# One-hots and moving operands of an edge product cut from 128 to 72 columns, on one core of Trainium2

## The chip, the cores and the metric

The kernel runs as one program on one core of a Trainium2 chip. The metric is device time in microseconds: the median of the runs, and for a profile the span from its first to its last instruction. Engines are named as the profile names them: PE (TensorE matmul) and PEld (its weight load), DVE (VectorE), ACT (ScalarE), POOL (GpSimd), SP (SyncE, which issues most of the direct DMAs).

## The reference, cut to what matters

A graph layer is followed by a feed-forward layer with eight experts, of which each row takes its best two. There are 3125 nodes of 256 features and 50,000 edges, sorted by destination. The change is in the graph layer's segment sum.

```python
# x is (3125, 256); src, dst, edge_weight are (50000,), sorted by dst
h    = layernorm(x)
agg  = segment_sum(edge_weight[:, None] * (h @ w_nbr)[src], dst, num_segments=3125)
x    = x + agg + h @ w_own + bias
xt   = layernorm(x)                      # then the router: softmax, top 2 of 8 experts
# expert e: y_e = gelu((norm(xt) * ln_g[e] + ln_b[e]) @ W1[e] + b1[e]) @ W2[e] + b2[e]
x    = x + sum over the two best e of weight_e * y_e
```

## The kernel before, in words

**Tiles, groups and chunks.** The nodes lie in 25 tiles of 128 rows (`NT`), with 32 empty rows ahead of them (`FRONT`). The 50,000 edges, padded, make 392 chunks of 128 edges; eight chunks (`CG`) make a group, and there are 49 groups (`NG`). With 16 edges a node on average, a chunk holds the edges of some 8 nodes and a group those of some 64. A group therefore sums into a window of 128 rows that begins 64 rows behind that of the group before: two groups to a tile, with an overlap of half a tile.

**The group product.** For every chunk POOL gathers the 128 source rows of `tab` (the normalised nodes in HBM) into `G` with one indirect DMA (L306). DVE writes the chunk's weighted one-hot `S` (L492): on partition e, the edge's weight stands in the column that is the edge's destination row in the window, and 0 elsewhere. PE then multiplies (L940, function `group`): for both halves of the 256 features it loads 128 columns of `G` as weights and lets `S` move past them, so that `ps_agg` collects features by rows. Each such fp32 product shows in the profile as two pairs of a weight load and a matmul, hence 32 pairs a group and 1568 in all. `G` and `S` are rings of three groups (`RING`, 24 slots). DVE's `add_group` (L569 to L572) adds a window's lower half to the sum of the tile before and puts the upper half into the next one.

**The tables.** `rel` is each edge's destination minus the first row of its group's window (`rel_base`, an iota on POOL). Before the loop the kernel counts the edges whose `rel` lies outside the window; if there is one, a slow path (`If(bad)`) computes the segment sums another way and rebuilds the tables.

**The loop over tiles.** Each engine has its own written order, and semaphores join them. In iteration i PE does: half of group 2i, the transpose of `z` of the tile before (L973), the other half, that tile's logits (L982), a transpose of expert rows (L1001), an expert tile's second layer (L1030), that node tile's ranks (L991, L992), an expert tile's first layer (L1014), the transpose of the tile's own rows (L951), another expert tile's transpose, group 2i+1, a second layer, the products with `w_own` and `w_nbr` (L961, L965) and a first layer. Expert tiles start in iteration 3; after the loop PE goes on with the expert tiles that are left.

POOL's queue is in order as well: four gathers of group 2i, two scatters of routed rows into buckets (L350, which wait for DVE's `place_i`), four gathers, a scatter of finished expert rows into the output (L362, which waits for DVE's `y`), eight gathers of group 2i+1, and one more scatter. A gather of group g waits until the product of group g-3 has freed its slots.

DVE's order has the one-hots laid between the steps of longer chains: eight in `zn_scale_of` (the second layer norm), six ahead of `so_far` (L661) and two behind it in `route` (the router's masks). In the last iterations there are no one-hots left to make.

Of the kernel before, what the change touches and what calls it, by code (L numbers as in the profile page):

```python
# [5 lines left out]
P = 128  # L6
# [3 lines left out]
ALU = mybir.AluOpType  # L10
# [4 lines left out]
FRONT = 32  # L15
CG = 8
# [3 lines left out]
EDGES_A_ROW = 16  # L20
# [3 lines left out]
def gnn_moe(nc, x, src_t, dst_t, wgt_t, w_nbr, w_own, bias, Wr, br, W1x, W2, out):  # L24
# [13 lines left out]
    D = x.shape[1]  # L38
# [12 lines left out]
    NTG = NT // TG  # L51
    BY_ACT = 4
    SLOTS = RING * CG
    Q = 4
    NQ = SLOTS // Q
    LEAD = 3
# [16 lines left out]
    with ctx:  # L73
        def sb(name, cols, dt=F32, parts=P):
            return ctx.enter_context(nc.sbuf_tensor(name, [parts, cols], dt))
# [12 lines left out]
        wx = sb("wx", NW * WX)  # L88
        xg_stage = [wx[:, k * TG * D:(k + 1) * TG * D] for k in range(NTG)]
        G = sb("G", SLOTS * D)  # L90
        S = sb("S", SLOTS * P)
        xs = sb("xs", NT * D)
        hid_t = sb("hid_t", 2 * KH * P)
        dst_row, inside = hid_t[:, 0:NCH], hid_t[:, NCH:2 * NCH]
# [182 lines left out]
        def _(pool):  # L277
# [12 lines left out]
            def iota(to, pattern, base, by_row):  # L290
                pool.iota(to, pattern, base=base, channel_multiplier=by_row,
                          allow_small_or_imprecise_dtypes=True).then_inc(consts_ready, 1)

            iota(iota_f[:, :], [[1, P]], 0, 0)
            iota(rel_base[:, :], [[-(P // 2), NG], [0, CG]], FRONT, 0)
            iota(iota_e[:, :], [[0, 2], [1, E]], 0, 0)
            iota(bucket_at[:, :], [[BUCKET, E]], P, 0)
            iota(node_id[:, :], [[P, NT]], 0, 1)
# [99 lines left out]
        def _(dve):  # L398
# [7 lines left out]
            def after(n):  # L406
                dve.wait_ge(dve_step, n)
# [16 lines left out]
            n = step(dve.tensor_tensor(rel[:, :], dst_sb[:, :], rel_base[:, :], ALU.add))  # L424
            after(n)
            step(dve.tensor_scalar(inside, rel[:, :], 0.0, None, ALU.is_ge))
            after(step(dve.tensor_scalar(dst_row, rel[:, :], float(P), None, ALU.is_lt)))
            after(step(dve.tensor_tensor(inside, inside, dst_row, ALU.mult)))
            after(step(dve.tensor_reduce(n_bad[:, 0:1], inside, AX.X, ALU.add)))
            dve.tensor_scalar(n_bad[:, 1:2], n_bad[:, 0:1], -1.0, float(NCH), ALU.mult, ALU.add).then_inc(edge_tables, 1)  # L430
# [54 lines left out]
            def one_hot(g, k):  # L485
                c = g * CG + k
                if g >= NG:
                    return
                s = c % SLOTS
                if k == 0 and g >= RING:  # L490
                    dve.wait_ge(group_done, g - RING + 1)
                last = dve.tensor_scalar(S[:, s * P:(s + 1) * P], iota_f[:, :], rel[:, c:c + 1], wgt_sb[:, c:c + 1],  # L492
                                         ALU.is_equal, ALU.mult)
                if k == CG - 1:
                    last.then_inc(s_ready, 1)

# [12 lines left out]
            with dve.If(bad):  # L509
                acc = y[:, 0:D]  # L510
                dve.wait_ge(s_ready, RING)
                dve.memset(acc, 0.0).then_inc(r_clear, 1)
                dve.sem_inc(r_added, 1)
                with dve.Fori(0, NT) as w:
                    with dve.Fori(0, NG) as g:
                        dve.wait_ge(r_done, w * NG + g + 1)
                        dve.wait_ge(r_clear, w + 1)
                        for k in range(CG):
                            last = dve.tensor_scalar(S[:, k * P:(k + 1) * P], iota_f[:, :],
                                                     dst_row[:, ds(g * CG + k, 1)], wgt_sb[:, ds(g * CG + k, 1)],  # L520
                                                     ALU.is_equal, ALU.mult)
                        last.then_inc(r_s, 1)
                        dve.wait_ge(r_done, w * NG + g + 2)
                        dve.wait_ge(r_added, w * NG + g + 1)
                        dve.tensor_tensor(acc, acc, ps_x[:, 0, 0:D], ALU.add).then_inc(r_added, 1)
                    dve.wait_ge(r_out, 16 * w + 16)
                    dve.sem_inc(carried, 1)
                    dve.tensor_scalar(dst_row, dst_row, float(-P), None, ALU.add)
                    dve.memset(acc, 0.0).then_inc(r_clear, 1)

                dve.wait_ge(r_clear, NT + 1)
                dve.tensor_scalar(own_place_i[:, 0:1], own_place_i[:, 0:1], 4, None, ALU.arith_shift_right)
                dve.tensor_scalar(own_place_i[:, 1:2], own_place_i[:, 1:2], EDGES_A_ROW - 1, None, ALU.bitwise_and
                                  ).then_inc(r_clear, 1)
                dve.wait_ge(r_clear, NT + 2)
                dve.tensor_copy(own_place[:, :], own_place_i[:, :])
                dve.tensor_scalar(rel[:, :], rel_base[:, :], 0.0, None, ALU.mult)
                dve.tensor_scalar(wgt_sb[:, :], rel_base[:, :], 0.0, None, ALU.mult).then_inc(r_clear, 1)
                dve.wait_ge(r_clear, NT + 3)
                rel_k = rel[:, :].rearrange("p (g k) -> p g k", k=CG)  # L540
                for k in range(CG):
                    last = dve.tensor_scalar(rel_k[:, :, k], rel_k[:, :, k], own_place[:, 0:1],
                                             float(FRONT + k * (P // EDGES_A_ROW)), ALU.add, ALU.add)
                dve.tensor_scalar(wgt_sb[:, :], wgt_sb[:, :], own_place[:, 1:2], 0.0, ALU.add, ALU.is_equal
                                  ).then_inc(r_clear, 1)
                dve.wait_ge(r_clear, NT + 4)
                dve.tensor_tensor(inside, rel[:, :], rel_base[:, :], ALU.subtract).then_inc(r_clear, 1)
                dve.wait_ge(r_clear, NT + 5)
                dve.tensor_scalar(idx[:, :], inside, float(FRONT), None, ALU.add).then_inc(r_tab, 1)
                dve.wait_ge(r_tab, 1)  # L550
                for c in range(SLOTS):
                    last = dve.tensor_scalar(S[:, c * P:(c + 1) * P], iota_f[:, :], rel[:, c:c + 1], wgt_sb[:, c:c + 1],
                                             ALU.is_equal, ALU.mult)
                last.then_inc(r_s, 1)

            def add_group(g):
# [345 lines left out]
        def _(pe):  # L902
# [24 lines left out]
            def group(g, part=range(CG)):  # L927
                for k in part:
                    c = g * CG + k
                    s = c % SLOTS  # L930
                    if g < RING:
                        pe.wait_ge(raw_ready, g + 1)
                    elif c % Q == 0:
                        pe.wait_ge(gathered[c // Q % NQ], 16 * Q * (c // SLOTS + 1))
                    if k == 0:
                        pe.wait_ge(s_ready, g + 1)
                        if g >= 2:
                            pe.wait_ge(group_added, g - 1)
                    for d in range(KD):
                        last = pe.matmul(ps_agg[:, g % 2, d * P:(d + 1) * P], G[:, s * D + d * P:s * D + (d + 1) * P],  # L940
                                         S[:, s * P:(s + 1) * P], start=(k == 0 and d == 0),
                                         stop=(k == CG - 1), skip_group_check=True)
                if CG - 1 in part:
                    last.then_inc(group_done, 1)
# [188 lines left out]
```

## Time and profile before

| what | us |
|---|---|
| median of 3 runs | 787.96 (787.26 to 788.04) |
| profiled execution | 788.4 |
| its span | 786.5 |
| PE busy, PEld busy | 678.9, 642.8 |
| POOL busy | 521.3 |
| DVE busy, ACT busy | 465.8, 250.5 |
| mean granted TensorE clock | 0.957 of full |

Busy shares are averages over stages with different limits, and PE's ends are modelled, so none of these rows says by itself what sets the time. The 1.9 us between the span and the profiled execution's own time lie around the program. A granted clock of 1.0 is 2.4 GHz and 0.5 is 1.2 GHz.

### The profile page before, as it was taken

What the parts mean: (1) busy time and instruction counts of PE and PEld (TensorE: products, weight loads), DVE (VectorE), ACT (ScalarE), POOL (GpSimd) and SP (SyncE); (2) the same over time, 40 slices, a digit from 0 to 9 for tenths busy, and PEclk for the clock granted to TensorE, in tenths of its full rate; (3) what the DMA queues carried; (4) which work ended last, traced back from release to release, by engine and by line L of the source; (5) the groups of instructions that cost most, each with busy time, mean ns of one, the idle gap of its engine ahead of it and who ended that gap; (6) DMA issues with size and microseconds to landing.
All of it is one profiled execution on the core that took longest, in us unless ns stands there. A gap on an engine that the chain in (4) does not pass through costs nothing. (4 is left out here: it accounts for less than half of the span.)

```text
span 786.5 us, 16038 instructions
## 1 busy us (share of the span) xinstructions
PE 678.9 (86%) x4820; PEld 642.8 (82%) x4820; DVE 465.8 (59%) x2552; ACT 250.5 (32%) x756; POOL 521.3 (66%) x524
## 2 busy tenths in 40 slices
PE   0346679999989999998999999999899989999991
PEld 0346579999889998987998998889898988899990
DVE  7746766556755775565568555855575556774010
ACT  3731122333222423241333333333323242333440
POOL 7643777777777777777777777777777776221220
PEclk9968879999999999998999999999999999999996
DMA  9995666766575667566666766576567565566630
GB/s 293 343 266 220 234 228 189 239 198 205 177 242 164 216 201 238 174 193 216 189 208 179 242 217 183 177 242 208 160 211 240 174 189 193 168 197 192 219 82 11
DMA packets 59082, 159.50 MB, mean 203 GB/s; under 512 B 10928, under 2 KB 36784, under 8 KB 50928
## 3 DMA queue, kind: packets, MB, share of 16 engines
q1 hardware_dynamic: 29856, 93.17, 34.5%
q0 software_dynamic: 29136, 65.23, 30.3%
q8 instruction: 45, 0.74, 0.4%
q14 instruction: 45, 0.37, 0.1%
HBM read 136.80 MB, written 21.56 MB: 201 GB/s over the span
## 5 line engine op out<-in xcount | busy, mean ns | idle before, releaser
L306 POOL DMA_INDIRECT G<-tab,idx x368 | 355.3, 966 | 122.0 <-issue 110.9
L940 PE MATMUL ps_agg<-S,G 128*128 128x128 f32 x1568 | 203.3, 289 | 53.4 <-DMA G<-tab,idx 30.3
L940 PEld LDWEIGHTS ps_agg<-S,G 128*128 128x128 f32 x1568 | 195.2, 204 | 58.2 <-DMA G<-tab,idx 34.9
L860 ACT ACTIVATE hid_t<-ps_h,wx 128x128 f32<-128x128 f32 x440 | 125.8, 368 | 345.1 <-PE ps_h L1014 345.1
L1014 PE MATMUL ps_h<-xe_t,wx 128*128 128x128 f32 x1760 | 209.6, 278 | 0.0
L1014 PEld LDWEIGHTS ps_h<-xe_t,wx 128*128 128x128 f32 x1760 | 205.9, 194 | 1.7
L1030 PE MATMUL ps_o<-w_sb,hid_t 128*128 x880 | 201.3, 382 | 0.1
L1030 PEld LDWEIGHTS ps_o<-w_sb,hid_t 128*128 128x128 f32 x880 | 164.6, 192 | 20.9 <-issue 0.3
L362 POOL DMA_INDIRECT out<-y,y_idx x55 | 89.1, 1620 | 82.7 <-DVE y L727 59.5
L492 DVE TENSOR_SCALAR S<-iota_f,rel,wgt_sb 128x128 f32<-128x128 f32 x392 | 130.0, 362 | 0.0
L724 DVE TENSOR_TENSOR y<-ps_o,wx 128x256 f32<-128x256 f32 x55 | 23.4, 425 | 133.8 <-PE ps_o L1030 128.9
L569 DVE TENSOR_TENSOR agg<-agg,ps_agg 128x128 f32<-128x128 f32 x48 | 13.8, 287 | 118.6 <-PE ps_agg L940 118.5
L350 POOL DMA_INDIRECT buckets<-zrow,place_i x50 | 49.8, 995 | 37.8 <-DVE place_i L688 23.5
L848 ACT ACTIVATE xe_t<-ps_t,wx 128x128 f32<-128x128 f32 x110 | 45.1, 471 | 84.9 <-PE ps_t L1001 84.9
L592 DVE TENSOR_SCALAR root<-root,vs 128x1 f32<-128x1 f32 x150 | 40.8, 272 | 3.0
L831 ACT ACTIVATE zrow<-z,nmr,root 128x256 f32<-128x256 f32 x50 | 27.2, 594 | 7.6 <-DVE nmr L629 7.6
L306 POOL DMA_INDIRECT G<-x,idx x24 | 23.5, 980 | 7.2 <-issue 6.9
L596 DVE SCALAR_TENSOR_TENSOR root<-root 128x1 f32<-128x1 f32 x150 | 24.2, 162 | 5.2
L965 PE MATMUL ps_x<-wnbr_sb,agg 128*128 128x256 f32 x100 | 25.7, 379 | 0.0
L961 PE MATMUL ps_x<-wown_sb,own_t 128*128 128x256 f32 x100 | 25.7, 379 | 0.0
L824 ACT ACTIVATE z_t<-ps_z 128x256 f32<-128x256 f32 x25 | 9.6, 385 | 49.5 <-PE ps_z L973 48.7
L727 DVE TENSOR_SCALAR y<-y,xe,is_new 128x256 f32<-128x256 f32 x55 | 23.6, 429 | 0.0
(118 smaller groups left out, 573.9 us busy)
## 6 DMA issues: line engine op xcount, KB each, us to landing
wx<-W1x SPq DMA_DIRECT2D x55, 1158.0 KB, 6.3
w_sb<-W SPq DMA_DIRECT2D x8, 1024.0 KB, 10.9
xe<-buckets SPq DMA_DIRECT2D x55, 129.0 KB
G<-tab,idx POOLq DMA_INDIRECT x368
xs<-x SPq DMA_DIRECT2D x5, 640.0 KB, 9.8
tab<-wx SPq DMA_DIRECT2D x5, 640.0 KB, 7.0
out<-xs SPq DMA_DIRECT2D x25, 128.0 KB
buckets<-pad SPq DMA_DIRECT2D x8, 129.0 KB, 8.4
```

What stands on the lines that cost most here:

```text
L306: pool.indirect_dma_start(out=to, out_offset=None, in_=rows, in_offset=bass.IndirectOffsetOnAxis(ap=at, axis=0)).then_inc(done, 16)
L350: pool.indirect_dma_start(out=buckets, out_offset=bass.IndirectOffsetOnAxis(ap=place_i[:, 2 * b + k:2 * b + k + 1], axis=0), in_=zrow[:, ( ...
L362: pool.indirect_dma_start(out=out, out_offset=bass.IndirectOffsetOnAxis(ap=y_idx[:, k:k + 1], axis=0), in_=y[:, k * D:(k + 1) * D], in_off ...
L492: last = dve.tensor_scalar(S[:, s * P:(s + 1) * P], iota_f[:, :], rel[:, c:c + 1], wgt_sb[:, c:c + 1], ALU.is_equal, ALU.mult)
L592: n = step(dve.tensor_scalar(r[:, 4:5], r[:, j + 1:j + 2], r[:, j + 1:j + 2], v[:, j + 1:j + 2], ALU.mult, ALU.mult))
L831: last = act.activation(zrow_v[:, t % 2, k, 0:D], z[:, :], ACT.Identity, bias=nmr[:, :], scale=root[:, 8 + 5:8 + 6])
L848: last = act.activation(xe_t[:, (k * KD + d) * P:(k * KD + d + 1) * P], ps_t[:, 0, d * P:(d + 1) * P], ACT.Identity, bias=wx[:, w * WX + A ...
L860: act.activation(hid_t[:, (k * KH + j) * P:(k * KH + j + 1) * P], ps_h[:, j // 4, j % 4 * P:(j % 4 + 1) * P], ACT.Gelu, bias=wx[:, w * WX ...
L940: last = pe.matmul(ps_agg[:, g % 2, d * P:(d + 1) * P], G[:, s * D + d * P:s * D + (d + 1) * P], S[:, s * P:(s + 1) * P], start=(k == 0 an ...
L961: pe.matmul(ps_x[:, 0, 0:D], own_t[:, d * P:(d + 1) * P], wown_sb[:, d * D:(d + 1) * D], start=(d == 0), stop=False)
L1014: last = pe.matmul(ps_h[:, j // 4, j % 4 * P:(j % 4 + 1) * P], wx[:, at:at + P], xe_t[:, (k * KD + d) * P:(k * KD + d + 1) * P], start=(d ...
L1030: last = pe.matmul(ps_o[:, 0, 0:D], hid_t[:, (k * KH + j) * P:(k * KH + j + 1) * P], w2_sb[:, ds(e * (KH * D) + j * D, D)], start=(j == 0) ...
```

## The change

Each chunk gets its own 72 of the group's 128 rows: chunk k's window begins 8·k rows into the group's window (`AHEAD`), and is 72 rows long (`SPAN`), so that chunk 7 ends at row 128. The one-hot of a chunk is 72 columns wide, the moving operand of its products too, and their output lands at an offset of 8·k columns of the feature half in `ps_agg`. `rel_base` steps by 8 from chunk to chunk, and the count of edges outside is against 72 rows. The number of instructions in the main path stays what it was; in the slow path seven small ones go.

```diff
+    AHEAD = P // 2 // CG
+    SPAN = P - (CG - 1) * AHEAD
...
-        S = sb("S", SLOTS * P)
+        S = sb("S", SLOTS * SPAN)
...
-            iota(rel_base[:, :], [[-(P // 2), NG], [0, CG]], FRONT, 0)
+            iota(rel_base[:, :], [[-(P // 2), NG], [-AHEAD, CG]], FRONT, 0)
...
-            after(step(dve.tensor_scalar(dst_row, rel[:, :], float(P), None, ALU.is_lt)))
+            after(step(dve.tensor_scalar(dst_row, rel[:, :], float(SPAN), None, ALU.is_lt)))
...
-                last = dve.tensor_scalar(S[:, s * P:(s + 1) * P], iota_f[:, :], rel[:, c:c + 1], wgt_sb[:, c:c + 1],
-                                         ALU.is_equal, ALU.mult)
+                last = dve.tensor_scalar(S[:, s * SPAN:(s + 1) * SPAN], iota_f[:, 0:SPAN], rel[:, c:c + 1],
+                                         wgt_sb[:, c:c + 1], ALU.is_equal, ALU.mult)
...
-                        last = pe.matmul(ps_agg[:, g % 2, d * P:(d + 1) * P], G[:, s * D + d * P:s * D + (d + 1) * P],
-                                         S[:, s * P:(s + 1) * P], start=(k == 0 and d == 0),
+                        at = d * P + k * AHEAD
+                        last = pe.matmul(ps_agg[:, g % 2, at:at + SPAN], G[:, s * D + d * P:s * D + (d + 1) * P],
+                                         S[:, s * SPAN:(s + 1) * SPAN], start=(k == 0 and d == 0),
                                          stop=(k == CG - 1), skip_group_check=True)
```

## Rows read from the trace of the kernel before

**Rows 1.** Waits of POOL, 200 to 630 us: us in total, times, longest.

```profile
POOL G L306 <- issue: 78.0, 256, 0.3
POOL buckets L350 <- issue: 9.8, 32, 0.3
```

**Rows 2.** Timeline of POOL: start us, length us, then what; idle before it in brackets.

```profile
69.99 1.00 POOL L350 DMA_INDIRECT buckets<-zrow,place_i  x1 [9.89 <-DVE place_i L688]
...
301.67 1.01 POOL L350 DMA_INDIRECT buckets<-zrow,place_i  x1 [0.30 <-issue]
...
328.49 1.01 POOL L350 DMA_INDIRECT buckets<-zrow,place_i  x1 [0.30 <-issue]
...
664.27 1.00 POOL L350 DMA_INDIRECT buckets<-zrow,place_i  x1 [4.67 <-DVE place_i L688]
```

**Rows 3.** Timeline of PE in one iteration of the loop.

```profile
313.33 2.05 PE L940 MATMUL ps_agg<-S,G 128*128 128x128 f32 x16 [1.89 <-DMA G<-tab,idx]
...
315.83 3.62 PE L1030 MATMUL ps_o<-w_sb,hid_t 128*128 x16
319.29 0.29 PE L991 MATMUL ps_x<-so_far,ones 128*128 128x16 f32 x2
```

**Rows 4.** Timeline of DVE in the same iteration.

```profile
320.96 0.21 DVE L688 CAST place_i<-place_f 128x2 int32<-128x2 f32 x1
```

**Rows 5.** Timeline of PEld, merged loads: at full clock, then at half.

```profile
314.88 0.30 PEld L940 LDWEIGHTS ps_agg<-S,G 128*128 128x128 f32 x2
315.11 0.53 PEld L982 LDWEIGHTS ps_x<-wr_sb,z_t 128*128 128x128 f32 x4
...
340.82 1.08 PEld L940 LDWEIGHTS ps_agg<-S,G 128*128 128x128 f32 x9
...
370.88 0.76 PEld L940 LDWEIGHTS ps_agg<-S,G 128*128 128x128 f32 x3
371.52 0.97 PEld L982 LDWEIGHTS ps_x<-wr_sb,z_t 128*128 128x128 f32 x4
```

**Rows 6.** Timeline of PE at the head of the kernel.

```profile
49.87 5.22 PE L940 MATMUL ps_agg<-S,G 128*128 128x128 f32 x32
54.93 1.03 PE L961 MATMUL ps_x<-wown_sb,own_t 128*128 128x256 f32 x4
...
56.66 1.95 PE L940 MATMUL ps_agg<-S,G 128*128 128x128 f32 x16
...
87.16 0.61 PE L991 MATMUL ps_x<-so_far,ones 128*128 128x16 f32 x2 [4.23 <-DVE so_far L661]
...
88.50 6.33 PE L940 MATMUL ps_agg<-S,G 128*128 128x128 f32 x32
```

**Rows 7.** PE in stretches: us, busy (instructions), granted clock, DMA share, GB/s.

```profile
52.00:54.00 2.00, 2.00 (x15) 0.76 1.03 404
...
92.00:94.00 2.00, 2.00 (x12) 0.52 0.98 283
```

**Rows 8.** Timeline of DVE at the head.

```profile
64.60 0.28 DVE L569 TENSOR_TENSOR agg<-agg,ps_agg 128x128 f32<-128x128 f32 x1
...
69.54 0.17 DVE L688 CAST place_i<-place_f 128x2 int32<-128x2 f32 x1
```

**Rows 9.** Groups by line on DVE: busy us, mean ns, idle before.

```profile
L492 DVE TENSOR_SCALAR S<-iota_f,rel,wgt_sb 128x128 f32<-128x128 f32 x392 | 130.0, 362 | 0.0
...
L727 DVE TENSOR_SCALAR y<-y,xe,is_new 128x256 f32<-128x256 f32 x55 | 23.6, 429 | 0.0
```

**Rows 10.** Timeline of PE: a half-clock spell in the loop, then the tail.

```profile
368.15 3.78 PE L940 MATMUL ps_agg<-S,G 128*128 128x128 f32 x16 [3.20 <-DMA G<-tab,idx]
...
376.82 0.29 PE L991 MATMUL ps_x<-so_far,ones 128*128 128x16 f32 x2
...
635.03 2.05 PE L940 MATMUL ps_agg<-S,G 128*128 128x128 f32 x16 [2.15 <-DMA G<-tab,idx]
...
659.44 0.61 PE L982 MATMUL ps_x<-wr_sb,z_t 128*128 128x8 f32 x4 [0.85 <-ACT z_t L824]
```

More of the change, by code:

```diff
@@ L539, in _ @@
                 dve.wait_ge(r_clear, NT + 3)
[L540 to L543, printed above, removed]
+                dve.tensor_scalar(rel[:, :], rel[:, :], own_place[:, 0:1], float(FRONT), ALU.add, ALU.add)
                 dve.tensor_scalar(wgt_sb[:, :], wgt_sb[:, :], own_place[:, 1:2], 0.0, ALU.add, ALU.is_equal
@@ L551, in _ @@
                 for c in range(SLOTS):
-                    last = dve.tensor_scalar(S[:, c * P:(c + 1) * P], iota_f[:, :], rel[:, c:c + 1], wgt_sb[:, c:c + 1],
-                                             ALU.is_equal, ALU.mult)
+                    last = dve.tensor_scalar(S[:, c * SPAN:(c + 1) * SPAN], iota_f[:, 0:SPAN], rel[:, c:c + 1],
+                                             wgt_sb[:, c:c + 1], ALU.is_equal, ALU.mult)
                 last.then_inc(r_s, 1)
```

## The prediction

> **What bounds the kernel now.** PE is the busiest engine, so I read first who waits for whom, beginning with POOL. Between 200 and 630 us POOL has no wait to speak of: what stands before its gathers is 0.3 us of issue each time, and no engine is named as late [rows 1]. Its timeline shows the borders of that state: it waits 9.89 us for DVE's `place_i` of tile 0, starts at 69.99, and from there goes on without a wait until it runs dry before 664.27, that is at 659.60 [rows 2]. So for 590 of 786 us the time is set by POOL's own list of 16 gathers, two bucket scatters and two output scatters an iteration, which takes about 26.8 us (the bucket scatter at 328.49 follows the one at 301.67 [rows 2]). PE is the one that waits in this loop, for instance 1.89 us before the second half of a group [rows 3]. Its work fits into POOL's period with some 2 us to spare.
>
> How late may PE become before POOL feels it? The tightest line that I find runs from a gather's landing over half a group, logits, a second layer and ranks to DVE's `place_i`, done at 320.96 + 0.21 = 321.17 [rows 4], while POOL comes for it at 328.49 - 0.30 = 328.19 [rows 2]: 7.0 us of slack.
>
> Three places are left where PE or DVE can move the end: the head, up to POOL's start at 69.99; the loop, only beyond 7.0 us of lateness; and the tail, from the last gathers on, where the chain that ended last is PE nearly throughout.
>
> **What a narrower product costs on PE.** The pace of the products is the interval between weight loads. At full clock nine loads of a group take 1.08 us and two take 0.30, so a step is 0.78/7 = 0.111 us [rows 5]. The logits load as many weights but move only 8 columns; four loads take 0.53, two 0.30: 0.115 us a step. At half clock the fourth load adds 0.97 - 0.76 = 0.21 us in the logits, and a group's three loads take 0.76 - 0.33 = 0.43 for two steps, which is 0.215 (0.33 is one load: 0.97 less three steps of 0.21) [rows 5]. With 8 moving columns or with 128 the step is the same: the load of 128 weight columns sets it. The change narrows the moving side alone, and 72 lies between 8 and 128. I take 0 gain a pair. The upper bound is what the moving columns would be worth if they did set the pace: a 256-column step is (3.62 - 0.38)/15 = 0.216 us, with 0.38 as the length of one [rows 3], so 0.105 us for 128 columns and 0.046 for 56.
>
> The Trainium skill has a rule that says otherwise. "TensorE: Matmul & The Clock Gate", Part 3, The mechanism, says that a weight load overlaps with matmuls in flight only where their row groups differ. All loads here use all rows, so by that rule load and stream would add up, and a pair would lose its 56 columns. This trace disagrees: 120 fewer columns in the logits shorten the step not at all.
>
> **What it costs on the clock.** What does fall is how many columns PE moves per unit of time in these products: 72 per load interval where it was 128. The clock of this trace falls and rises with what PE does. At the head PE had idled while ACT normalised rows, and starts group 1 at 49.87 at half clock [rows 6]. The stretch from 52 to 54 us has a mean of 0.76, so full clock came after 48% of it, near 52.96: 3.1 us of 128-wide products brought it back [rows 7]. Later, PE begins at 87.16 with ranks (16 and 8 columns wide) and transposes and enters the 128-wide products at 88.50 [rows 6]. There the stretch 92 to 94 has a mean of 0.52, so the rise came near 93.92 [rows 7], 6.8 us after work began and 5.4 after the wide products did. Narrow work that kept the weight loads busy has not brought the clock back there. I conclude that 72-wide products, though their loads follow as densely, restore the clock badly and guard it less well around a wait. The count of such cases is small, so this is the weakest step.
>
> **The sum.** It is made against the profiled execution, 788.4 (span 786.5 and 1.9 around it).
>
> Head, group 1: 32 pairs at half clock throughout are 32 x 0.2135 = 6.83 us; they took 54.93 - 49.87 = 5.06 [rows 6]. That is +1.8. Lower bound 0, if the clock rises as before.
>
> Head, products of tile 0: eight 256-wide ones took 56.66 - 54.93 = 1.73 us at full clock [rows 6]. If the clock has not risen by then, they take up to 3.46. Wide work needed 3.1 us to restore it, so nearly all runs slow: +1.5 (bounds 0 and +1.73). The chain then goes over DVE (sum, norm, `z`, `zn_scale_of`, `route`) to `place_i`, where DVE is never waiting: `add_group` starts at 64.60 with no idle before it and `place_i` begins at 69.54 [rows 8].
>
> Head, one-hots: 8 in `zn_scale_of` and 6 in `route` ahead of `so_far` lie in that chain. A one-hot takes 362 ns in the mean, and the 256-wide operation of the same kind, with two per-row operands, 429 [rows 9]: 67/128 = 0.52 ns a column, 29 ns for 56. 14 x 0.029 = -0.4 us. Bounds: 0, and -2.2 if all of an instruction scaled (0.362 x 56/128 x 14). I take the slope, which is the nearest row. Head together: +2.9, which moves POOL's start and with it the whole loop.
>
> Loop: 0. The other 378 one-hots shorten DVE, which is not waited for. PE's half-clock spells become more frequent. One of them stands in the trace: after a 3.20 us wait, landing to ranks took 376.82 - 368.15 = 8.67 us instead of 319.29 - 313.33 = 5.96 [rows 3, 10], and POOL took no notice of the 2.7 us. Even a doubling of the 5.96 stays inside 7.0.
>
> Tail, first spell: after the 2.15 us wait at 635.03 [rows 10], PE has no slack to the end except short waits around the last tiles' norms. In the trace of before the sixteen pairs after that wait ran at full clock (2.05). With 72-wide halves on both sides of the wait I expect a spell like that at 368.15, prolonged because the products themselves don't end it: 2.7 from that row, at most 5.96 more; I take +3.4.
>
> Tail, second spell: PE waits again for the norm and logits of the tile before the last (0.85 us before 659.44 [rows 10]) and has only narrow work between those waits. Half a group at half clock costs 16 x 0.102 = 1.6 us more and the products behind it up to 1.73; half of both, as part falls into the waits: +1.7 (bounds 0 and 3.4).
>
> The small tables (`rel_base`, the count) keep their sizes: 0, they lie in the first microseconds under the load of `x`. Sum: 2.9 + 0 + 3.4 + 1.7 = +8.0, so 796.4 for a profiled execution. The median lies 0.44 below the profiled one, hence 796.0.
>
> **Rivals.**
>
> *The clock does not mind.* If a dense row of weight loads is enough, only the one-hots are left: 787.96 - 0.4 = 787.5, no difference. For it: most groups of before ran at full clock beside waits up to 2 us; against it: the late rise at 93.9. Chance 0.27.
>
> *The moving columns do set the pace* (the other side: faster). Then a pair gains 0.046 us at full clock. Group 1 gains 32 x 0.046 = 1.5, some 2.1 with its slow part; the one-hots 0.4; in the tail half of group 46 gains 16 x 0.046 = 0.7, half of group 48 as much, and group 47 between them at most 0.2 more, by my estimate, as its own gathers land only shortly before it. Together 4.1: 788.0 - 4.1 = 783.9. It decides only if the step falls below 0.111, and the logits row speaks against it. The loop would not move either way, being POOL's. By the rule of the Trainium skill told above, under which load and stream add up, the same 56 columns go and the time is this one. Chance 0.07.
>
> *PE becomes the loop's bound.* PE needs about 26.8 - 1.9 = 24.9 us an iteration. Beyond 1.9 us of loss, that is 3.8 us of half clock in each iteration, it falls behind POOL, and once 7.0 us late it drags POOL along. With 5.4 us of half clock in each (loss 2.7) the 21 iterations with expert tiles would add 21 x 0.8 - 7.0 = 10 to the sum: 806. Against it: when PE is late its waits vanish, and with them what lowers the clock. Chance 0.08.
>
> *The slow path is taken.* Some edge may lie outside its chunk's 72 rows. From the inputs (16 edges a node, 8 nodes a chunk) the places in the 72 rows run from 28 to 52, so I give it 0.01; it would take milliseconds (25 rounds of 392 gathers, at 0.3 us of issue alone [rows 1] 2.9 ms).
>
> **How the numbers follow.** My forecast has 0.57: 796.0, and for itself 790.5 to 802 (head 1 to 3.3, tail 2 to 10). The range 786.8 to 802.0 takes in the first rival and leaves out the faster one, the bound one and the ends. A measurement of this kernel tells about 0.2% (1.6 us) from no change. Slower by more: 0.57 + 0.08, less a little for a small clock loss, 0.64. Same: 0.26. Faster: 0.10, the second rival and the upper bound of the one-hots.
>
> **What the next profile would show.** Right: load steps in the groups still 0.111; POOL's start later than 69.99 by 2 to 4 us and the loop after it as long as before, 590 us; group 1 near 6.8 us; more low spells in the loop; mean clock below 0.957; more than 151 us from PE's wait near 635 to the end of the span (786.5 - 635.0 before). Wrong: group steps under 0.10, or the same clock rows as before with a POOL start near 69.6, or a POOL that waits inside the loop. The prediction fails if narrow products hold the clock as well as wide ones do.

## The result, and the profile after

The changed kernel is slower: 798.0 us (median of 4 runs, 797.4 to 798.84) against 788.0 (4 runs, 787.26 to 789.44), a ratio of 1.0125 with a 95% interval of 1.0108 to 1.0143. Its profiled execution took 798.84, with a span of 797.0, which is 10.5 more than before. The mean granted clock fell from 0.957 to 0.927.

I read the profile after in the order of the prediction: POOL first, then the head, the load step, the tail.

Here are POOL's waits from 200 to 630 us (us in total, times, longest) in the changed kernel, and under them its timeline:

```profile
POOL G L308 <- issue: 77.4, 254, 0.3
...
POOL out L364 <- DVE y L726: 1.2, 4, 0.3
```

```profile
76.17 0.99 POOL L352 DMA_INDIRECT buckets<-zrow,place_i  x1 [11.66 <-DVE place_i L687]
...
661.87 1.62 POOL L364 DMA_INDIRECT out<-y,y_idx  x1 [0.30 <-issue]
...
670.38 1.00 POOL L352 DMA_INDIRECT buckets<-zrow,place_i  x1 [6.88 <-DVE place_i L687]
```

Engines are named in POOL's loop only for single waits of 0.3 us, which is what an issue takes there: DVE's `y` four times (above) and ACT's `zrow` three times, where the kernel before has one of each beside [rows 1]. POOL starts at 76.17 where it started at 69.99 [rows 2], and runs dry at 661.87 + 1.62 = 663.49. So the 10.5 us lie at three places: the start is 6.2 later, the list took 587.3 instead of 589.6, and from its end to the end of the span there are 133.5 us instead of 126.9: +6.2 - 2.3 + 6.6.

**The head.** PE of the changed kernel, then DVE:

```profile
52.58 6.94 PE L940 MATMUL ps_agg<-S,G 128*128 128x72 f32 x32
59.31 2.01 PE L961 MATMUL ps_x<-wown_sb,own_t 128*128 128x256 f32 x4
...
62.60 1.90 PE L940 MATMUL ps_agg<-S,G 128*128 128x72 f32 x16
```

```profile
43.11 1.41 DVE L474 BATCH_NORM_STATS2 stat_r<-G 128x6 f32<-128x256 f32 x4 [8.08 <-DMA G<-x,idx]
```

Group 1 took 59.31 - 52.58 = 6.73 us from its start to the next products, where it took 5.06 [rows 6], and the products of tile 0, whose form was not changed, took 62.60 - 59.31 = 3.29 instead of 1.73. The record of the clock shows no fall at this place (it says 1.00 from 54 to 58 us); the pace says that it was at half: four 256-wide pairs (a pair is a weight load and its matmul) last 2.01 where they lasted 1.03 [rows 6]. The same 1.00 stands through the head of mm72_hot128, mm72_head and mm86 below, at the same slow pace. The Trainium skill warns of this ("TensorE: Matmul & The Clock Gate", Part 1, Seeing it yourself: the recorded events of the gate are not always to be trusted), and here the record and the pace do disagree, 1.00 against a doubled duration.

The last row says something else. DVE's wait for the last gathers of raw rows of `x` ended at 43.11. In the profile of before it ended earlier:

```profile
40.38 1.40 DVE L472 BATCH_NORM_STATS2 stat_r<-G 128x6 f32<-128x256 f32 x4 [5.08 <-DMA G<-x,idx]
```

In the twelve other profiles below it ends between 41.72 and 43.19, with 128-wide products as with narrow ones (42.91 in before_fill2, whose groups are those of before). So 2.7 of the 6.2 us are a transfer that landed early in the one profile of before, not the change. From that landing to POOL's start are 69.99 - 40.38 = 29.61 us before and 76.17 - 43.11 = 33.06 after: +3.45 for the change itself.

**The load step and the one-hots.** Merged loads of PEld inside a group, and two groups of the page by line (busy us, mean ns, idle before), of the changed kernel:

```profile
344.87 1.75 PEld L940 LDWEIGHTS ps_agg<-S,G 128*128 128x128 f32 x15
...
346.72 0.30 PEld L940 LDWEIGHTS ps_agg<-S,G 128*128 128x128 f32 x2
```

```profile
L308 POOL DMA_INDIRECT G<-tab,idx x368 | 352.6, 958 | 126.6 <-issue 110.6
...
L494 DVE TENSOR_SCALAR S<-iota_f,rel,wgt_sb 128x72 f32<-128x72 f32 x392 | 115.8, 327 | 0.0
```

(1.75 - 0.30) / 13 = 0.1115 us a step, against 0.111 with 128 columns [rows 5]. A one-hot fell from 362 ns [rows 9] to 327.

**The tail.** PE from the logits of the tile before the last, first before, then after; then the clock of the changed kernel (us, busy and instructions, granted clock, DMA share, GB/s):

```profile
660.16 1.95 PE L940 MATMUL ps_agg<-S,G 128*128 128x128 f32 x16
...
662.95 2.03 PE L940 MATMUL ps_agg<-S,G 128*128 128x128 f32 x16
...
676.44 5.40 PE L1030 MATMUL ps_o<-w_sb,hid_t 128*128 x16
```

```profile
640.56 2.00 PE L940 MATMUL ps_agg<-S,G 128*128 128x72 f32 x16 [0.64 <-DMA G<-tab,idx]
...
664.97 0.61 PE L982 MATMUL ps_x<-wr_sb,z_t 128*128 128x8 f32 x4 [0.85 <-ACT z_t L823]
665.69 2.76 PE L940 MATMUL ps_agg<-S,G 128*128 128x72 f32 x16
...
669.05 3.67 PE L940 MATMUL ps_agg<-S,G 128*128 128x72 f32 x16
672.94 1.91 PE L961 MATMUL ps_x<-wown_sb,own_t 128*128 128x256 f32 x4
...
676.35 3.83 PE L1030 MATMUL ps_o<-w_sb,hid_t 128*128 x16
686.55 5.40 PE L1030 MATMUL ps_o<-w_sb,hid_t 128*128 x16 [0.41 <-issue]
```

```profile
664.00:668.00 4.00, 3.15 (x23) 0.82 0.80 196
668.00:672.00 4.00, 4.00 (x21) 0.50 0.02 7
672.00:676.00 4.00, 4.00 (x14) 0.50 0.41 87
676.00:680.00 4.00, 4.00 (x18) 0.90 0.19 44
```

After a wait of 0.64 us at 640.56 the half group runs at full pace (2.00), so the first spell of the forecast is not there. The second is, and it is large. The first half of group 48 takes 2.76 instead of 1.95, the second 3.67 instead of 2.03, and the products behind it 676.35 - 672.94 = 3.41, where 1.73 is full pace. From one logits to the second layer behind the next are 686.55 - 664.97 = 21.58 us against 676.44 - 659.44 = 17.00: +4.6 ([rows 10] has the first of these logits). Of the other 2.0 us of the tail's 6.6, 1.6 come from PE being behind POOL at the end of the loop (the logits at 664.97 begin 1.48 after POOL ran dry, in [rows 2, 10] 0.16 before it), and 0.4 from the rest.

**The loop.** PE, DVE, ACT and POOL from 200 to 630 us, changed kernel and then before (busy of PE, PEld, DVE, ACT, POOL with instructions, granted clock, DMA share, GB/s):

```profile
200.00:630.00 430.00, 418.51 (x2973) 397.46 (x2972) 258.79 (x1442) 133.72 (x420) 331.72 (x323) 0.95 0.68 205
```

```profile
200.00:630.00 430.00, 406.70 (x2969) 386.48 (x2968) 268.23 (x1450) 133.57 (x420) 332.19 (x321) 0.98 0.66 203
```

PE is busy 11.8 us longer and its clock lower; POOL has no wait for it in this stretch and issues no fewer instructions.

### The profile page after: what moved, and what is told of

Same layout as the page of the kernel before. It is cut to its first block and busy times, and to the rows that moved or that the text cites. A ratio compares the mean times of both kernels' runs of the same rounds, so it can differ in the third digit from the quotient of the medians.

```text
span 797.0 us, 16038 instructions
## 1 busy us (share of the span) xinstructions
PE 706.4 (89%) x4820; PEld 668.8 (84%) x4820; DVE 454.8 (57%) x2552; ACT 250.2 (31%) x756; POOL 518.3 (65%) x524
## 5 line engine op out<-in xcount | busy, mean ns | idle before, releaser
L940 PE MATMUL ps_agg<-S,G 128*128 128x72 f32 x1568 | 212.0, 298 | 34.0 <-ACT G L802 23.0
L940 PEld LDWEIGHTS ps_agg<-S,G 128*128 128x128 f32 x1568 | 208.2, 216 | 36.5 <-ACT G L802 23.1
L859 ACT ACTIVATE hid_t<-ps_h,wx 128x128 f32<-128x128 f32 x440 | 125.5, 368 | 357.6 <-PE ps_h L1014 357.6
L1030 PE MATMUL ps_o<-w_sb,hid_t 128*128 x880 | 210.5, 394 | 0.9 <-issue 0.9
L1030 PEld LDWEIGHTS ps_o<-w_sb,hid_t 128*128 128x128 f32 x880 | 170.9, 199 | 24.4 <-issue 1.3
L494 DVE TENSOR_SCALAR S<-iota_f,rel,wgt_sb 128x72 f32<-128x72 f32 x392 | 115.8, 327 | 0.0
L961 PE MATMUL ps_x<-wown_sb,own_t 128*128 128x256 f32 x100 | 29.5, 423 | 0.0
L965 PE MATMUL ps_x<-wnbr_sb,agg 128*128 128x256 f32 x100 | 28.5, 411 | 0.0
(118 smaller groups left out, 588.0 us busy)
```

The lines of the kernel that those rows point to most:

```text
L494: last = dve.tensor_scalar(S[:, s * SPAN:(s + 1) * SPAN], iota_f[:, 0:SPAN], rel[:, c:c + 1], wgt_sb[:, c:c + 1], ALU.is_equal, ALU.mult)
L859: act.activation(hid_t[:, (k * KH + j) * P:(k * KH + j + 1) * P], ps_h[:, j // 4, j % 4 * P:(j % 4 + 1) * P], ACT.Gelu, bias=wx[:, w * WX ...
L940: last = pe.matmul(ps_agg[:, g % 2, at:at + SPAN], G[:, s * D + d * P:s * D + (d + 1) * P], S[:, s * SPAN:(s + 1) * SPAN], start=(k == 0 a ...
L961: pe.matmul(ps_x[:, 0, 0:D], own_t[:, d * P:(d + 1) * P], wown_sb[:, d * D:(d + 1) * D], start=(d == 0), stop=False)
L965: last = pe.matmul(ps_x[:, 0, 0:D], agg_v[:, t % 3, d, :], wnbr_sb[:, d * D:(d + 1) * D], start=False, stop=(d == KD - 1))
L1030: last = pe.matmul(ps_o[:, 0, 0:D], hid_t[:, (k * KH + j) * P:(k * KH + j + 1) * P], w2_sb[:, ds(e * (KH * D) + j * D, D)], start=(j == 0) ...
```

## The experiments

Twelve kernels ran. In the table, "landed" is where DVE's last wait for the raw gathers ends, "start" is POOL's first bucket scatter, "between" is the time from the one to the other, "list" runs from the start to the end of POOL's last scatter ahead of its wait in the tail, "tail" from that end to the end of the span. All are of one profile each, in us; ratios are against the kernel before on the same chip, where its median was 787.4 to 789.1, so that medians of different rows compare only roughly.

| kernel | landed | start | between | list | tail | span | median | ratio (95%) |
|---|---|---|---|---|---|---|---|---|
| before | 40.38 | 69.99 | 29.61 | 589.6 | 126.9 | 786.5 | 788.0 | |
| changed | 43.11 | 76.17 | 33.06 | 587.3 | 133.5 | 797.0 | 798.0 | 1.0125 (1.0108 to 1.0143) |
| hot72_mm128 | 41.72 | 71.15 | 29.43 | 587.8 | 126.8 | 785.7 | 787.41 | 0.9985 (0.9971 to 0.9999) |
| mm72_hot128 | 42.59 | 75.91 | 33.32 | 588.7 | 132.8 | 797.4 | 798.08 | 1.0118 (1.0090 to 1.0146) |
| mm72_head | 42.27 | 74.90 | 32.63 | 588.3 | 128.1 | 791.3 | 791.2 | 1.0034 (1.0019 to 1.0049) |
| mm72_mid | 42.08 | 72.16 | 30.08 | 588.0 | 128.7 | 788.9 | 789.6 | 1.0024 (1.0008 to 1.0040) |
| mm72_tail | 42.78 | 72.20 | 29.42 | 589.0 | 131.7 | 792.9 | 794.83 | 1.0079 (1.0054 to 1.0104) |
| mm86 | 42.02 | 75.49 | 33.47 | 588.8 | 129.2 | 793.5 | 793.28 | 1.0064 (1.0039 to 1.0089) |
| mm100 | 42.21 | 72.72 | 30.51 | 587.2 | 126.8 | 786.7 | 788.56 | 1.0019 (0.9997 to 1.0041) |
| after_fill | 42.30 | 74.62 | 32.32 | 588.0 | 129.6 | 792.2 | 795.66 | 1.0096 (1.0057 to 1.0135) |
| after_fill2 | 42.91 | 70.39 | 27.48 | 589.2 | 130.3 | 789.8 | 787.43 | 0.9987 (0.9967 to 1.0008) |
| hot72_mm128_fill | 42.15 | 71.01 | 28.86 | 587.7 | 125.4 | 784.1 | 787.38 | 0.9992 (0.9972 to 1.0012) |
| hot72_mm128_fill2 | 43.19 | 70.75 | 27.56 | 586.8 | 127.2 | 784.8 | 784.47 | 0.9939 (0.9916 to 0.9962) |
| before_fill2 | 42.91 | 70.81 | 27.90 | 587.7 | 125.5 | 784.0 | 786.1 | 0.9983 (0.9968 to 0.9998) |

### Which half of the change costs: one-hots or products

`hot72_mm128` writes the one-hots 72 wide into 128-wide slots that were cleared once, and multiplies 128 columns. Its edit is shown against the changed kernel, cut to the loop's two places; the clearing of `S` is left out.

```diff
-                last = dve.tensor_scalar(S[:, s * SPAN:(s + 1) * SPAN], iota_f[:, 0:SPAN], ...
+                at = s * P + k * AHEAD
+                last = dve.tensor_scalar(S[:, at:at + SPAN], iota_f[:, 0:SPAN], ...
...
-                        last = pe.matmul(ps_agg[:, g % 2, at:at + SPAN], ..., S[:, s * SPAN:(s + 1) * SPAN], ...
+                        last = pe.matmul(ps_agg[:, g % 2, d * P:(d + 1) * P], ..., S[:, s * P:(s + 1) * P], ...
```

> One-hots 72 wide, written into 128-wide slots that are zeroed once; products 128 wide as before. Clock theory (72-wide products lower PE's clock and that is the whole loss): clock rows as before (mean 0.95 to 0.96), group 1 about 5 us, time 785.0 to 788.0, that is the one-hots' 0.4 us in the head chain and at most the 2.3 us that POOL's list took less in the changed kernel. Rival (the narrow one-hots themselves, or what they do to POOL and the gathers, cause the loss): 794 to 798.

`mm72_hot128` keeps the one-hots of before and multiplies 72 of their columns. Its edit, and those below up to mm100, are against the kernel before.

```diff
+                    lo, n = (k * 8, P - (CG - 1) * 8) if True else (0, P)
                     for d in range(KD):
+                        at = d * P + lo
-                        last = pe.matmul(ps_agg[:, g % 2, d * P:(d + 1) * P], ..., S[:, s * P:(s + 1) * P], ...
+                        last = pe.matmul(ps_agg[:, g % 2, at:at + n], ..., S[:, s * P + lo:s * P + lo + n], ...
```

> One-hots 128 wide as before; the products move only the chunk's 72 columns of them. Clock theory: 796 to 800, mean clock 0.92 to 0.935, load steps in the groups still 0.111 us at full clock, start of POOL's unbroken list 3 to 6 us later than in the kernel before. Rival (one-hots): 787 to 789, clock 0.957.

The products alone give 1.0118, the whole change 1.0125; the one-hots alone 0.9985, a gain at the edge of the noise (the interval ends at 0.9999). The whole loss sits in the narrower moving operand, and the rival that forecast no difference is out. That the loss goes by way of the clock is tried further below.

### Where the narrow products cost

The same edit with another condition: `if g < 2` (mm72_head), `if 2 <= g < 46` (mm72_mid), `if g >= 46` (mm72_tail).

> As the kernel before, but the products of groups 0 and 1 alone are 72 wide. Clock theory with the head's price as the changed trace shows it (group 1 +1.7, products of tile 0 +1.6): 790.5 to 792. If the late landing of the last raw gathers (43.1 instead of 40.4 us) belongs to the change: 793 to 795. If the head costs nothing: 787.5 to 788.5.

> As the kernel before, but the products of groups 46, 47 and 48 alone are 72 wide. Clock theory, price of the tail: one long half-clock spell around group 48 costs 3 to 5 us, 790.5 to 793. Rival (the tail's loss comes from PE being late at the loop's end, so from the loop): 787.5 to 789.

> As the kernel before, but the products of groups 2 to 45 alone are 72 wide; head and tail as before. Clock theory: more half-clock spells in the loop, but POOL's list goes on unbroken and the loop takes 588 to 591 us; what remains is PE's lateness at the loop's end, 0 to 3 us: 787.5 to 791. Rival (PE becomes the loop's bound): above 795, with waits of POOL inside the loop.

With two narrow groups at the head, group 1 and the products behind it run at half pace as in the whole change. PE of mm72_head:

```profile
51.76 6.94 PE L942 MATMUL ps_agg<-S,G 128*128 128x72 f32 x32
58.49 2.01 PE L963 MATMUL ps_x<-wown_sb,own_t 128*128 128x256 f32 x4
```

The stretch from landing to start is 32.63 against 29.61 before, +3.0, and the time +0.34%, inside what was expected. With narrow groups 46 to 48 the time is +0.79% (794.83, above the 790.5 to 793 expected), and the spell that I had forecast after the wait near 635 does appear. PE of mm72_tail:

```profile
636.65 2.00 PE L942 MATMUL ps_agg<-S,G 128*128 128x72 f32 x16 [2.52 <-DMA G<-tab,idx]
...
639.57 4.88 PE L1032 MATMUL ps_o<-w_sb,hid_t 128*128 x16
...
666.46 3.67 PE L942 MATMUL ps_agg<-S,G 128*128 128x72 f32 x16
```

Here the wait was 2.52 us; the second layer behind it took 4.88, where 3.62 is full pace [rows 3]. The second layer lost 1.3 us there, not the 3.4 of the forecast, and the large loss is again in group 48 (its second half takes 3.67). Such a spell doesn't need narrow products: in hot72_mm128_fill2, below, whose products are all 128 wide, the same half group took 3.02 us after a wait of 2.12. The middle alone costs 0.24% (interval 0.08 to 0.40), although POOL's list is as long as in the other profiles (588.0). In its profile +0.5 us lie ahead of POOL's start (group 2 is narrow there) and +1.8 in the tail, in which PE begins the logits 661.28 - 660.16 = 1.1 us after POOL ran dry, where before it was 0.16 ahead. That lateness isn't shown to come from the narrow middle: it is 1.1 in mm72_head too and 1.6 in mm72_tail, whose middles are 128 wide. The three parts sum to 0.34 + 0.24 + 0.79 = 1.37%, the whole edit has 1.18% (0.90 to 1.46). So the loss lies at the places that the prediction had, head and tail, with a small rest in the middle.

### How wide is wide enough

`mm86` moves 86 columns, offset by 6 a chunk, and `mm100` 100 columns, offset by 4; one-hots as before. This is the line of mm86; mm100 has 4 in place of 6.

```diff
+                    lo, n = (k * 6, P - (CG - 1) * 6) if True else (0, P)
```

> Products 100 wide at offsets of 4 rows a chunk, all groups; one-hots as before. If the cost is proportional to the columns left out (28 of the 56): 792 to 794. If the clock rises and holds as with 128 columns once the products are dense enough: 787.5 to 790, group 1 about 5 us and no half-clock spell longer than 3.4 us around group 48. If any product narrower than the weight load sets the clock back: 796 to 799.

> One-hots 128 wide as before, products move 86 columns, offset by 6 rows a chunk. It lies between 72 (798.1) and 100 (788.6). If the loss goes with the columns left out: 42 of 56 of 10 us, 795.6. If the clock is lost only below some width: either near 798 or near 788.6, with group 48 and the products behind it at half clock or at full clock accordingly. No gain by theory of either kind in the load step: 0.111 us.

PE of mm86, then of mm100, each with group 1, the products behind it and the second half of group 48:

```profile
51.52 6.97 PE L942 MATMUL ps_agg<-S,G 128*128 128x86 f32 x32
58.27 1.98 PE L963 MATMUL ps_x<-wown_sb,own_t 128*128 128x256 f32 x4
...
669.73 2.00 PE L942 MATMUL ps_agg<-S,G 128*128 128x86 f32 x16
```

```profile
51.71 6.25 PE L942 MATMUL ps_agg<-S,G 128*128 128x100 f32 x32
57.79 1.05 PE L963 MATMUL ps_x<-wown_sb,own_t 128*128 128x256 f32 x4
...
665.00 2.01 PE L942 MATMUL ps_agg<-S,G 128*128 128x100 f32 x16
```

The loss is not in proportion to the columns left out. At 100 columns it is nearly gone (788.56, an interval that holds 1), though group 1 took 6.08 and not the 5 that I had expected; at 86 it is 0.64% (793.28, where proportion would give 795.6), at 72 1.18%. And the places part: with 86 columns the head is as slow as with 72 (group 1 in 58.27 - 51.52 = 6.75), while group 48 already runs at full pace (2.00). The loads follow each other as densely at all these widths: at full clock sixteen of them take 1.86 to 1.87 us with 72, 86, 100 and 128 columns. So what differs between these kernels is how many columns move. For the widths 72 and 128 that rests on four profiles each: group 1 took 6.73 to 6.74 with 72 (changed, mm72_hot128, mm72_head, after_fill) and 4.88 to 5.32 with 128 (before, hot72_mm128, mm72_mid, mm72_tail). For 86 and 100 there is one profile each. A rule for other kernels does not follow from this.

### Is it the clock? Useless wide products

If the cause is the clock, then useless 256-wide products in PE's idle time must give the loss back, though they add work. The changed kernel (the edit is against it) gets some between groups 0 and 1, while PE waits for ACT's rows, and three in the last tiles; what they write is overwritten.

```diff
+            def fill(n):
+                for _ in range(n):
+                    pe.matmul(ps_agg[:, 1, 0:D], wown_sb[:, 0:P], wown_sb[:, 0:D], start=True, stop=True)
...
+                if i == 0:
+                    fill(20)                 # after_fill2: 28
                 own_transpose(i)
...
             z_transpose(NT - 2)
+            fill(2)
             logits(NT - 2)
             own_transpose(NT - 1)
             group(NG - 1, range(CG // 2))
+            fill(1)
             ranks(NT - 2)
```

> The changed kernel with 256-wide products of no use in PE's idle time: 20 between groups 0 and 1, two ahead of the logits and one ahead of the ranks of the tile before the last; their results go to a bank that is overwritten or not read. Clock theory: group 1 runs at full clock (3.6 us instead of 6.7) and so do tile 0's products (1.7 instead of 3.3), the head gains 4 to 5 us; group 48 and what follows gain 2 to 4 us: 789 to 793. Rival (it is not the clock but the narrow products' own pace or their offset writes): 797 to 800, no faster than the changed kernel.

> The changed kernel with a longer fill at the head: 28 useless 256-wide products between groups 0 and 1 instead of 20, so that they last to about the transpose of tile 0's rows near 51 us; the same three in the tail as in the run before it. Clock theory: group 1 runs near 3.6 us (32 steps of 0.111) instead of 6.9, tile 0's products in 1.73 instead of 3.3, POOL starts near 71 to 73, the span is near 788 and the time 788 to 792. Rival (narrow products lose the clock at once by themselves, whatever ran before): group 1 above 5 us although the fill ended right ahead of it, and the time as with the shorter fill, 795.7.

PE of after_fill, then of after_fill2:

```profile
37.61 10.47 PE L1036 MATMUL ps_agg<-wown_sb 128*128 128x256 f32 x40
51.29 0.69 PE L951 MATMUL ps_z<-ident,xn_t 128*128 128x128 f32 x2 [3.21 <-ACT xn_t L810]
51.77 6.94 PE L940 MATMUL ps_agg<-S,G 128*128 128x72 f32 x32
...
668.92 1.99 PE L940 MATMUL ps_agg<-S,G 128*128 128x72 f32 x16
```

```profile
37.61 13.54 PE L1036 MATMUL ps_agg<-wown_sb 128*128 128x256 f32 x56
51.90 0.44 PE L951 MATMUL ps_z<-ident,xn_t 128*128 128x128 f32 x2 [0.76 <-ACT xn_t L810]
52.17 3.69 PE L940 MATMUL ps_agg<-S,G 128*128 128x72 f32 x32
55.70 1.08 PE L961 MATMUL ps_x<-wown_sb,own_t 128*128 128x256 f32 x4
...
661.11 0.61 PE L982 MATMUL ps_x<-wr_sb,z_t 128*128 128x8 f32 x4
...
664.62 1.98 PE L940 MATMUL ps_agg<-S,G 128*128 128x72 f32 x16
...
678.17 5.40 PE L1030 MATMUL ps_o<-w_sb,hid_t 128*128 x16 [0.20 <-issue]
```

The first try missed at the head: the fill ended 3.21 us before PE's next work, the granted clock of 52 to 60 us is 0.50, and group 1 took as long as without it; the time, 795.66, is above the 789 to 793 expected. With eight calls more the gap is 0.76 us, the clock of 52 to 60 us is 1.00, and the same 72-wide group runs in 3.69, the first four pairs behind it in 1.08. POOL then starts 27.48 us after the landing, earlier than in the kernel before. In the tail the second half of group 48 takes 1.99 and 1.98, as before the change (2.03), instead of 3.67, and from one logits to the second layer behind the next are 678.17 - 661.11 = 17.06 us in after_fill2, where the kernel before has 17.00 and the changed one 21.58. The time of after_fill2 is 787.43, a ratio of 0.9987 (0.9967 to 1.0008): with the one-hots and the products 72 wide the loss against before is gone. (Before with fills of its own, below, has 0.9983, so that at most some tenths of a per cent stay.) The cause is the clock; a cost of the narrow products themselves (their offsets in `ps_agg`, their step) would have stayed.

The mean granted clock of the whole span would have misled here. It is 0.927 in the changed kernel, 0.932 in after_fill2 and 0.926 in mm72_mid, at ratios of 1.0125, 0.9987 and 1.0024. What costs time is where the half clock falls: in the loop, where POOL's list sets the time, it costs little (0.24% in mm72_mid). (In mm72_head the mean is even 0.970, because the record has 1.00 through its slow head.)

### The version to keep

`hot72_mm128` with the same fills in its head (24, then 34 calls), and three ahead of the last tile's logits:

> One-hots 72 wide and products 128 wide, with 24 useless 256-wide products between groups 0 and 1 and three ahead of the last tile's logits, where PE idles. Clock theory: group 1 takes 3.6 us instead of 5.1 to 5.5 (gain 1.5 to 1.9), the second layer behind the last logits 3.5 instead of 5.3 (gain 1.8): 783.5 to 785. Rival (the half clock at those two places is hidden by other work): 787 to 788.

> One-hots 72 wide, products 128 wide, 34 useless products at the head instead of 24 (they should end near 50.6 us) and three ahead of the last tile's logits. Clock theory: group 1 in 3.6 us instead of 5.5, tile 0's products as before, 1.73, POOL starts some 1.5 to 2 us earlier than the 71.15 of the kernel without fill, the span is near 782 to 784 and the time near 785, under both kernels. Rival (the head isn't set by PE there): no change against 787.4.

> The kernel before with the same useless products as the best version (34 calls between groups 0 and 1, three ahead of the last tile's logits): one-hots 128 wide and products 128 wide. If the gain of that version is the clock's at the head and in the tail alone, this takes 784.5 to 785.5. If the narrower one-hots carry their part beside it (0.15% by the run without fills), 786. If they carry most, 787 to 788. Group 1 should take 3.7 us and the second layer after the last logits 3.7 us either way.

Of these the first two are edited from the changed kernel and the last from the kernel before. With 24 calls the fill ended 4.86 us before the next work and the head gained little (28.86 from landing to start, 29.43 without); its time, 787.38, is not the 783.5 to 785 expected, and its ratio against before, 0.9992, is no change. With 34, PE of hot72_mm128_fill2:

```profile
52.53 3.74 PE L944 MATMUL ps_agg<-S,G 128*128 128x128 f32 x32
56.10 1.03 PE L965 MATMUL ps_x<-wown_sb,own_t 128*128 128x256 f32 x4
...
633.41 3.02 PE L944 MATMUL ps_agg<-S,G 128*128 128x128 f32 x16 [2.12 <-DMA G<-tab,idx]
...
676.46 3.71 PE L1034 MATMUL ps_o<-w_sb,hid_t 128*128 x16
```

Group 1 in 3.74, the second layer behind the last logits in 3.71 where it had been 5.40. The median is 784.47, a ratio of 0.9939 (0.9916 to 0.9962), under both kernels. `before_fill2` is the kernel before with the same fills and 128-wide one-hots: 786.1, a ratio of 0.9983 (0.9968 to 0.9998). So the fills bring about 0.2% by themselves and the one-hots 0.15% by hot72_mm128; together that would be 0.32%, and 0.61% was measured. The two profiled executions don't show the difference (spans of 784.8 and 784.0), so whether the rest is a gain or scatter between chips stays open.

## Why the prediction was right

The forecast was 796.0, slower, by the clock; it came out at 798.0, slower, by the clock. The sum was +8.0 on the span; the span grew by 10.5, of which 2.7 (the landing) less 2.3 (the list) are of other origin. That leaves 10.1, of which 1.6, PE's lateness at the end of the loop, are not shown to belong to the change. That the sum came so near is partly luck: a spell of 3.4 us that it held did not come, and 2.9 us more than it held came at another place. By the steps:

- **POOL bounds the loop, 0 there.** Right: POOL has no wait for an engine beyond 0.3 us, while PE does 11.8 us more from 200 to 630. The list came out 2.3 us shorter (a gather 958 ns in the mean after 966), but over all fourteen profiles it runs from 586.8 to 589.6 without order by one-hot or product, so I put no cause to it.
- **The load step sets the pace, 0 gain.** Right: 0.1115 us with 72 moving columns, 0.111 with 128. The rule of the Trainium skill that the prediction weighed ("TensorE: Matmul & The Clock Gate", Part 3, The mechanism: overlap of load and stream only between different row groups) would have taken 0.046 us off each step; the trace after disagrees with it as that of before did. (The 0.38 us that the prediction took for the length of one 256-wide product stands in other rows than [rows 3]; it is right.)
- **Head, group 1 +1.8 and products +1.5.** Measured 6.73 - 5.06 = +1.7 and 3.29 - 1.73 = +1.6. That dense narrow products did not bring the clock back here is what mm72_hot128, mm72_head and mm86 show. The rows from which the prediction concluded it did not carry it: in the late rise at 93.92 only the 0.9 us of ranks were narrow (87.16 to the transposes at 88.03), and the 5.4 us before the rise were 128 wide, where the head had needed 3.1. The prediction called this its weakest step; the conclusion was right, its ground was not.
- **Head, one-hots -0.4.** The price of one was nearly right (362 to 327 ns, 35 for 56 columns against 29 forecast). Three pairs of kernels that differ in the one-hots alone give the stretch from landing to start: 29.61 and 29.43, 33.32 and 33.06, 27.90 and 27.56; that is -0.2 to -0.3 us.
- **Head together +2.9.** +3.45 from landing to start (the three parts measured sum to 3.0). POOL's start at 76.17 lies outside the "later by 2 to 4" that I had written, because of the 2.7 us of the landing; the prediction took one profile's landing for the kernel's.
- **Tail, first spell +3.4.** This step was mis-sized. In the changed kernel the wait before that half group was 0.64 us, and no spell came. In mm72_tail it was 2.52, the spell came, and the second layer lost 1.3 us; but a like spell came in hot72_mm128_fill2 with wide products, so that narrow ones aren't shown to be its cause. A PE that is late waits less; the prediction said so of the loop and did not apply it to the tail. That this shortened the wait here is argued from the rows, not tried apart.
- **Tail, second spell +1.7, at most 3.4.** Mis-sized the other way: +4.6 from one logits to the second layer behind the next. I had taken half of one half-group and of the products; both halves of group 48 lost (0.8 and 1.6) and the products all that they could (1.7), and the wait before the next logits is as long as before (1.29 in both), so none of it was hidden. The two terms sum to 5.1, the tail grew by 6.6; 1.6 of that is PE's lateness at the end of the loop, for which the sum had no term.

The rivals: that the clock doesn't mind is ruled out by mm72_hot128 and by after_fill2 together. That the moving columns set the pace is ruled out by the step. PE as the loop's bound: PE did come closer to it (418.51 of 430 us busy), and POOL took no notice. The slow path was not taken; POOL's list would show it.

What stays open: PE's lateness behind POOL at the end of the loop is 1.5 us in the changed kernel and 1.1 in mm72_mid, but also 1.1 in mm72_head and 1.6 in mm72_tail, whose loops are wide, and 659.45 - 657.56 = 1.9 in hot72_mm128_fill2, whose products are all wide. What sets it was not tried.

## What to carry to other kernels

Before narrowing a product's moving side, look at what sets its step: where it is the weight load, as here, the columns are free, and taking them away can cost the clock beside waits. It costs time only where PE's own chain sets the end, here in the head and in the tail. Narrow the operand's production (the one-hots) and leave the product wide. Where PE idles ahead of a chain that sets the end, useless wide products right up to that chain can be worth their time (here 0.17% for the kernel before, and the whole loss of the changed one); a fill that ended 3.21 us early left group 1 as slow as without it.

## What the runs showed of the hardware

- Thirty-two fp32 pairs without a gap between them, at the same load step, and starting at half clock, ran at half pace to their end with 72 and with 86 moving columns (6.73 and 6.75 us), came to full pace late with 100 (57.79 - 51.71 = 6.08) and earlier with 128 (5.06). Where they started at full clock, the 72-wide ones kept it: 3.69 us in after_fill2, granted clock 1.00.
- The clock's record can be silent: in the head of the changed kernel it has 1.00 from 54 to 58 us, and behind it unchanged products take 3.29 us instead of 1.73, while for mm100 it has 0.50 from 52 to 56. A mean granted clock over such a stretch comes out too high. The pace of a product whose form is known is the better witness.
- The landing of the last of the raw gathers varies by 2.8 us between the fourteen profiles (40.38 to 43.19), and POOL's start moves along: it follows 29.42 to 30.08 us behind in the four with 128-wide products at the head and no fill. A difference of starts read from one profile of each kernel holds that scatter.
